# A two-layer block on one core: from three stages over all groups to one staggered turn per group

### What does this kernel compute?

```python
# mixing layer (per image, L = 256 positions)
u = _ln_c(x);  xbcdt = u @ W_in                     # 64 -> 128 + 16 + 16 + 8
dt = softplus(xbcdt[..., 160:] + dt_bias)           # 8 heads
V_scaled = V * (dt * -exp(A_log))[..., None]        # V = xbcdt[..., :128]
KV = einsum('bls,blhp->bhsp', B_ssm, V_scaled)      # over the whole image
y = einsum('bls,bhsp->blhp', C_ssm, KV) + V * D_param
x = x + (layernorm(y) * gamma + beta) @ W_out       # 128 -> 64
# experts
xf = _ln_t(x);  logits = xf @ Wg + bg
top_w, top_i = top_k(logits, 2);  w = softmax(top_w)
for e in range(8):                                  # all 8 experts are computed for all positions
    h = gelu(xf @ W1[e] + b1[e])                    # 64 -> 256
    out += w_dense[:, e:e+1] * (h @ W2[e] + b2[e])  # 256 -> 64
x = x + out
```

### Which lines change?

The three loops become one loop of turns from g = -4 to 7. In the turn of g the engines do the experts of g, the routing of a = g+1, the mixing of b = g+2, the input product and softplus of c = g+3, and the first norm and transposes of d = g+4; what lies outside 0 to 7 is left out, so the first four turns have no experts. All that is not an expert product shares PSUM banks 6 and 7: the input product is cut into three parts (3, 3 and 2 tiles), and y is computed for one image at a time in a single bank. Softplus is evaluated once for each group in place of once for all, the second norm moves from two turns ahead of its experts to one, and the buffers hold one to three groups in place of eight.

```diff
...
-        ut = sb("ut", [P, GROUPS * GT], F16)
-        v = sb("v", [P, GROUPS * GT])
-        v_lo = sb("v_lo", [P, GROUPS * GT], F16)
-        bd = sb("bd", [P, GROUPS * TILES, BD])
-        b_hi = sb("b_hi", [P, GROUPS * TILES, D_STATE], F16)
-        b_lo = sb("b_lo", [P, GROUPS * TILES, D_STATE], F16)
+        ut = [sb(f"ut{i}", [P, GT], F16) for i in range(3)]
+        v = [sb(f"v{i}", [P, GT]) for i in range(2)]
+        v_lo = sb("v_lo", [P, GT], F16)
+        bd = sb("bd", [P, TILES, BD])
+        b_hi = sb("b_hi", [P, TILES, D_STATE], F16)
+        b_lo = sb("b_lo", [P, TILES, D_STATE], F16)
...
+        shared = [bank(6), bank(7)]
+        PARTS = ((0, 3), (3, 6), (6, 8))
+        VBD_BANK = (0, 1, 1)
+
+        def vbd_p(part):
+
+            n = PARTS[part][1] - PARTS[part][0]
+            return shared[VBD_BANK[part]][:, 0:n * VBD].rearrange("p (t n) -> p t n", n=VBD)
+
+        kv_p, kg_p, yo_p = shared[0][:, 0:P], shared[0][:, P:P + RG], shared[0]
+        rg_p = banks[3][:, :].rearrange("p (k n) -> p k n", k=2)[:, :, 0:IMAGES // 2 * RG]
+        ut_p, xt_p = shared[1].bitcast(F16), shared[1].bitcast(F16)
+        logits_p, wdt_p, sum_p = shared[1], shared[1], shared[1]
         z_p = [banks[1], banks[0]]
...
+            def turn(g):
+                a, d = g + 1, g + 4
                 for p in range(EXPERTS):
-                    e = p - 4
-                    if e >= 1:
-                        add_expert(pool, g, e)
-                    if e < 0 and g > 0:
-                        add_expert(pool, g - 1, e + EXPERTS)
-                    if p == STATS and g < GROUPS - 2:
-                        scales(g + 2)
-                if last:
+                    if p >= 5 and has(g):
+                        add_expert(pool, g, p - 4)
+                    if p < 4 and has(g - 1):
+                        add_expert(pool, g - 1, p + 4)
+                    if p == 0 and has(a):
+                        finish_mix(a)
+                    if p == 1 and has(a):
+                        scales(a)
+                    if p == 5 and has(d):
+                        scales_in(d)
+                    if p == 7 and has(d):
+                        low_half(d)
+                        add_bw(d)
+                if g == GROUPS - 1:
                     for e in range(4, EXPERTS - LATE):
                         add_expert(pool, g, e)
 
@@ -424,40 +412,57 @@
             for to, of in small:
...
+            def copy_vbd(g, part):
+
+                act.wait_ge(S["vbd_psum"], 3 * g + part + 1)
+                if part == 0 and g > 0:
+                    act.wait_ge(S["b_split"], g)
+                if part == 0 and g > 1:
+                    act.wait_ge(S["kvt_psum"], g - 1)
+                t0, t1 = PARTS[part]
+                act.activation(v[g % 2][:, t0 * P:t1 * P].rearrange("p (t n) -> p t n", n=P),
+                               vbd_p(part)[:, :, 0:D_INNER], ACT.Copy, scale=1.0 / WSCALE)
+                act.activation(bd[:, t0:t1, :], vbd_p(part)[:, :, D_INNER:VBD], ACT.Copy,
+                               scale=1.0 / WSCALE).then_inc(S["vbd_sbuf"], 1)
+
+            def softplus(g):
+
+                act.wait_ge(S["zneg_ready"], g + 1)
+                act.activation(ez[:, :, :], zneg[:, :, :], ACT.Exp).then_inc(S["ez_ready"], 1)
+                act.wait_ge(S["ez_ready"], g + 1)
+                if g > 0:
+                    act.wait_ge(S["dt_ready"], g)
+                act.activation(lz[:, :, :], ez[:, :, :], ACT.Ln, bias=1.0).then_inc(S["lz_ready"], 1)
+
...
+            def turn(g):
+                a, b, c, d = g + 1, g + 2, g + 3, g + 4
+                for p in range(EXPERTS):
+                    if p == 3 and has(c):
+                        softplus(c)
+                    if has(g):
+                        for unit in range(HALVES * p, HALVES * (p + 1)):
+                            gelu(g, unit)
+                    if p == 0 and has(c):
+                        copy_vbd(c, 0)
+                    if p == 1 and has(c):
+                        copy_vbd(c, 1)
+                    if p == 1 and has(b):
+                        copy_kvt(b)
+                    if p == 2 and has(b):
+                        copy_kg(b)
+                    if p == 2 and has(c):
+                        copy_vbd(c, 2)
+                    if p == 3 and has(a):
+                        flip_out(a)
+                    if p >= 4 and has(b):
+                        squares(b, p - 4)
+                    if p == 6 and has(a):
+                        tanh_of(a)
+                        copy_wdt(a)
+                    if p == 7 and has(d):
+                        copy_ut(d)
...
+            def vbd_of(g, part):
+
+                if part == 0:
+                    pe.wait_ge(S["ut_sbuf"], g + 1)
+                    if g == 0:
+                        pe.wait_ge(vbd_split, 1)
+                    elif g == 1:
+                        pe.wait_ge(S["vbd_sbuf"], 3)
+                    else:
+                        pe.wait_ge(S["o_copied"], IMAGES * (g - 1))
+                if part == 2:
+                    pe.wait_ge(S["vbd_sbuf"], 3 * g + 2)
...
-            def y_of(g, b, first):
+            def y_of(g, b):
 
                 if b == 0:
                     pe.wait_ge(S["rg_sbuf"], g + 1)
-                if not first:
-                    pe.wait_ge(S["o_copied"], IMAGES * g + b + 1 - IMAGES)
+                else:
+                    pe.wait_ge(S["o_copied"], IMAGES * g + b)
                 for j in range(TPI):
                     t = TPI * b + j
...
                 pe.wait_ge(S["xs_ready"], g + 1)
-                if g > 0:
-                    pe.wait_ge(S["xt_sbuf"], g)
-                if g > 2:
-                    pe.wait_ge(S["out_ready"], g - 2)
+                if g < GROUPS - 1:
+                    pe.wait_ge(S["rg_sum"], g + 2)
+                else:
...
+            def turn(g):
+                a, b, c, d = g + 1, g + 2, g + 3, g + 4
+                if g == 0:
                     pe.wait_ge(w_split, 1)
-                    pe.wait_ge(S["rg_sum"], GROUPS)
-                    logits_of(0)
-                    pe.wait_ge(S["o_copied"], IMAGES * GROUPS)
-                pe.wait_ge(S["xt_sbuf"], g + 1)
+                    pe.wait_ge(prep_act, PREP_B1_S)
+                if has(g):
+                    pe.wait_ge(S["xt_sbuf"], g + 1)
                 for p in range(EXPERTS):
-                    for r in ((0, 1) if first else () if last else (g + 1,)):
-                        if r > 0 and p == logits_at(r):
-                            logits_of(r)
-                        if p == logits_at(r) + 2:
-                            flip_gates(r)
-                    if p == FINAL and not first:
+                    if has(g):
+                        first_products(g, p, g == 0)
+                    if p == 0 and has(c):
+                        vbd_of(c, 0)
+                    if p == 1 and has(b):
+                        kv_of(b)
+                    if p == 2 and has(b):
+                        rg_of(b, 0)
+                    if p >= 4 and has(b):
+                        y_of(b, p - 4)
+                    if has(g) and p >= BEHIND:
+                        second_product(g, p - BEHIND)
+                    elif has(g - 1) and p < BEHIND:
+                        second_product(g - 1, p - BEHIND + EXPERTS)
+                    if p == 0 and has(c):
+                        vbd_of(c, 1)
+                    if p == 1:
+                        if has(b):
+                            kg_of(b)
+                        if has(c):
+                            vbd_of(c, 2)
+                    if p == 2 and has(b):
+                        rg_of(b, 1)
+                    if p == 3 and has(a):
+                        flip(a)
+                    if p == 4 and has(a):
+                        logits_of(a)
+                    if p == 5 and has(g - 1):
                         flip_sum(g - 1)
-                    if p == FLIP and g < GROUPS - 2:
-                        flip(g + 2)
-                    first_products(g, p, first)
-                    if p >= BEHIND:
-                        second_product(g, p - BEHIND)
-                    elif not first:
-                        second_product(g - 1, p - BEHIND + EXPERTS)
-                if last:
+                    if p == 6 and has(a):
+                        flip_gates(a)
+                    if p == 7 and has(d):
+                        transposes(d)
...
+            def turn(g):
+                a, b, c, d = g + 1, g + 2, g + 3, g + 4
+                if g == 0:
                     dve.wait_ge(b2_loaded, 32)
                 for p in range(EXPERTS):
-                    e = p - BEHIND - 1
-                    if e >= 0:
-                        weigh(g, e)
-                    elif g > 0:
-                        weigh(g - 1, e + EXPERTS)
-                    for r in ((0, 1) if first else () if last else (g + 1,)):
```

(196 more changed lines are left out.)

262 lines of the change are left out of this document (132 added, 130 removed).

### Where does the old version spend its time?

The page is one execution under the profiler, slowest core; times in us unless marked ns, Lnnn a source line. Parts: engine busy times, 40 slices in busy tenths (PEclk is TensorE's granted clock), DMA queues, the critical chain, the costliest instruction groups (busy, mean ns, idle before and its releaser), DMA issues.

```text
span 367.6 us, 6155 instructions
## 1 busy us (share of the span) xinstructions
PE 298.7 (81%) x2116; PEld 135.5 (37%) x2116; DVE 218.1 (59%) x668; ACT 198.4 (54%) x381; POOL 159.1 (43%) x131
## 2 busy tenths in 40 slices
PE   0456563696764468799999999999999999999993
PEld 0345452585653432233333333333333333323331
DVE  5599926967479741937547556556556566322323
ACT  1244454134553596275665666566566566666560
POOL 4487760018778840442433433434344343144131
PEclk9999999999699599899999999999999999999998
DMA  7560000000000002537343442243332252354200
GB/s 211 115 90 2 0 2 1 2 2 0 0 3 0 0 3 75 159 59 167 90 96 73 93 96 71 59 130 70 95 102 65 57 131 74 52 132 82 56 2 29
DMA packets 47263, 23.36 MB, mean 64 GB/s; under 512 B 6896, under 2 KB 46464, under 8 KB 47232
## 3 DMA queue, kind: packets, MB, share of 16 engines
q1 hardware_dynamic: 46032, 22.84, 26.8%
q10 hardware_dynamic: 1200, 0.13, 0.3%
HBM read 20.59 MB, written 2.36 MB: 62 GB/s over the span
## 4 chain that ended last, share of the span: by engine, by line
PE 56%; DVE 3%; issue 1%; ACT 0%; DVEq 0%
PE bank L693 30%; PE bank L681 22%; PE bank L726 1%; PE bank L651 1%; PE bank L710 1%; PE bank L719 1%; DVE wy L1011 0%; DVE acc L260 0%; DVE hw L998 0%; DVE gate L994 0%; DVE idx L982 0%; DVE out_s L1020 0%; DVE top L975 0%; DVE wd L1001 0%; DVE hw L999 0%
## 5 line engine op out<-in xcount | busy, mean ns | idle before, releaser
L542 ACT ACTIVATE v<-bank,b_c 128x1024 f32<-128x1024 f32 x128 | 137.0, 1110 | 71.1 <-PE bank L681 71.1
L693 PE MATMUL bank<-v,w_s 128*64 128x512 f32 x512 | 123.6, 605 | 1.8 <-DVE wy L1011 1.8
L1011 DVE SCALAR_TENSOR_TENSOR wy<-bank,b_c,v_lo 128x512 f32<-128x512 f32 x64 | 48.0, 751 | 103.5 <-PE bank L693 93.0
L260 POOL TENSOR_TENSOR acc<-acc,wy 128x512 f32<-128x512 f32 x46 | 61.0, 1326 | 100.3 <-DVE wy L1011 100.3
L681 PE MATMUL bank<-xt,w_hi 64*128 64x512 f16 x512 | 77.8, 383 | 1.2 <-ACT v L542 1.1
L693 PEld LDWEIGHTS bank<-v,w_s 128*64 128x64 f32 x512 | 31.4, 136 | 66.2 <-issue 63.1
L681 PE MATMUL bank<-xt,w_lo 64*128 64x512 f16 x256 | 49.1, 380 | 0.0
L681 PEld LDWEIGHTS bank<-xt,w_hi 64*128 64x128 f16 x512 | 19.3, 95 | 48.9 <-ACT v L542 25.3
L381 POOL TENSOR_TENSOR rstd_y<-veps_y,neg_half 128x8 f32<-128x8 f32 x8 | 18.4, 2303 | 37.9 <-DVE veps_y L952 37.9
L376 POOL TENSOR_TENSOR rstd<-veps,neg_half 128x8 f32<-128x8 f32 x8 | 13.2, 1647 | 32.7 <-DVE veps L780 32.7
L580 PE MATMUL bank<-vbd_hi,ut 128*128 128x152 f16 x64 | 16.6, 330 | 9.9 <-ACT ut L440 9.9
(11 more groups left out here) (124 smaller groups left out, 404.1 us busy)
## 6 DMA issues: line engine op xcount, KB each, us to landing
v_lo<-gates_dram SPq DMA_DIRECT2D x128, 128.0 KB, 4.5
out_dram<-out_s SPq DMA_DIRECT2D x8, 256.0 KB, 4.6
w<-in_L_ffn_W_dram SPq DMA_DIRECT2D x2, 512.0 KB, 5.8
x<-in_x_dram SPq DMA_DIRECT2D x2, 256.0 KB, 3.2
w_s<-in_L_ffn_W_dram SPq DMA_DIRECT2D x1, 512.0 KB, 8.1
gates_dram<-wdt SPq DMA_DIRECT2D x8, 32.0 KB, 1.8
w_vbd<-in_L_conv_W_in_dram ACTq DMA_DIRECT2D x2, 36.0 KB, 3.6
w_vbd<-in_L_conv_W_in_dram ACTq DMA_DIRECT2D x2, 2.0 KB, 5.0
```

The lines of the kernel that those rows point to most:

```text
L260: eng.tensor_tensor(acc[:, :], first[:, :], wy[e % WBUFS][:, :], ALU.add).then_inc(S["acc_added"], 1)
L542: act.activation(h32[c % BUFS], z_p[c % 2][:, :], ACT.Gelu, bias=b1_c[:, c:c + 1], scale=1.0 / WSCALE).then_inc(S["h_ready"], 1)
L693: ins = pe.matmul(y_p[e % 2][k * C:(k + 1) * C, :], w2_s[:, c, :], h32[c % BUFS][:, k * HALF:(k + 1) * HALF], start=(c == HALVES * e), sto ...
L1011: dve.scalar_tensor_tensor(out=wy[e % WBUFS][:, :], in0=y_p[e % 2], scalar=b2_c[:, e:e + 1], in1=gb[e], op0=ALU.add, op1=ALU.mult).then_in ...
```

### How fast was the old version?

| | |
|---|---|
| time, median of 3 runs | 367.77 us (367.39 to 367.84) |
| the profiled execution's own time | 369.52 us |
| its span | 367.6 us |
| PE busy | 298.7 us (81%) |
| PE weight loads | 135.5 us (37%) |
| VectorE (DVE) busy | 218.1 us (59%) |
| ScalarE (ACT) busy | 198.4 us (54%) |
| GpSimd (POOL) busy | 159.1 us (43%) |

### Did it help?

Slower: a run takes 4.5% more time than it did.

The changed kernel takes 382.89 us (median of 4 runs, 382.44 to 387.38) against 367.58 us before; the ratio is 1.0448 with a 95% interval of 1.0368 to 1.0529. It is slower by 15.3 us. The prediction said 374 us with a range of 355 to 391: the direction and the range were right, the size of the loss was forecast at 6 us and is two and a half times that. The profiled execution took 382.6 us with a span of 380.8 us. The profiled execution of the kernel before took 369.5 us, 2 us above its median, so the two traces are 13.2 us apart where the medians are 15.3 us apart.

What follows compares the result with a forecast made beforehand. The prediction took the experts, with TensorE fully busy, to set the end. From 367.8 us it summed - 46 + 35 + 13 + 12 + 5 - 13 to 374 us, range 355 to 391.

Steps and rivals of the forecast that it cites:

- Experts earlier: Start of the experts at 131.25 us: group 0 alone needs about 85 us through the four earlier turns, a gain of 46 us.
- Moved TensorE work: KV, y, input product, transposes and f32 products enter a full TensorE: about 6.5 us per group, 35 us for 4 to 6 groups.
- Wait of rg for the copy of kg: `rg_of` behind the first products waits for both gelus and the copy of kg: about 2 us in six turns, 12 us.
- Table loads of softplus: Softplus in every turn swaps ScalarE tables ahead of the gelus: about 2.7 us of stall in each of five turns, 13 us.
- Overlap: Stalls on the engines that overlap each other: 13 us taken off the sum.
- The gate chain and VectorE's load in one step: VectorE's second norm beside softplus inputs, and tanh and gate copy blocking ScalarE within one step: 5 us in sum, partly hidden.

### Why the size was wrong: the gate chain, and a clock that was not in the sum

**Main cause.** In the changed kernel the experts start 48.6 us earlier, but everything that was moved behind that start costs 61.8 us. By the traces the 61.8 us are 36.5 us of TensorE work that now stands between expert products, 19.1 us more of waits in TensorE's program order (25.0 us after: 13.2 for the gates, 10.3 for kg, 1.5 for kvt; 5.9 us before), and about 6 us of matmuls at the lower clock, as estimated below. The largest of the waits is one misplaced instruction: a tanh of 0.25 us on ScalarE. With it moved ahead of the two gelus of its step the kernel took 369.06 us instead of 382.9. Against the kernel before, timed beside each, the loss fell from 15.3 to 2.1 us: that one instruction is nearly the whole loss, but without it the change still gains nothing.

**Experts earlier, forecast 46 us: right.** The prediction estimated that group 0 needs 85 us through all stages. The gelu table is loaded at 82.64 us instead of 131.25, 48.6 us earlier. The 85 us were estimated without a sum of parts, so that they came so near is luck in part.

**Moved TensorE work, forecast 35 us at 6.5 us a full turn: right.** In turns 2 to 3 of the changed trace, at full clock, the matmuls of one group hold TensorE for: y four times 0.44 us, input product 1.37, KV 0.69, the product with kvt 0.42, rg 1.71, transposes 0.55; together 6.5 us. The parts fall away as groups run out: 4.58 us (KV, kvt, rg, y) x 6 + 1.37 x 5 + 0.55 x 4 = 36.5 us. Two errors cancel in the forecast's 6.5 us: at 0.08 us each the 24 matmuls of KV were priced at 1.9 us and take 0.69, and y, input product, KV and transposes together came to 5.0 us, which left 1.5 us for the f32 products, where rg and kvt take 2.1. It is cheap for so many matmuls because they follow each other without waits; the page's busy column, which for the y products alone gives 15.8 + 15.6 us for all groups, would have priced them at 3.9 us a group instead of 1.76. (The matmuls of these two groups overlap each other, so their sum counts time twice.)

**Wait of rg for the copy of kg, forecast about 2 us in six turns, 12 us: right as a wait, wrong as a price.** Five waits of 1.78 us and one of 1.42 stand there, 10.3 us. But with rg moved behind the second product, where no such wait exists, the kernel took 379.85 us, only 3.0 us less: TensorE then waited 1.9 us a turn for VectorE, which runs the softplus inputs, the second norm and the rg constant back to back. In sum 10.3 us of waits went and 7.6 us came. The wait was one of several of nearly the same length side by side.

**Table loads of softplus, forecast 2.7 us in five turns, 13 us: wrong in this order of the work.** They are there, three of 1.28 us a turn, but TensorE waits for no gelu behind them. With Exp and Ln replaced by Copy (softplus left out) the kernel took 380.55 us, 2.3 us less, and TensorE's waits were the same. With rg moved as well it took 378.76 us, where the move of rg alone gave 379.85. The prediction compared them with the 1.15 us that ScalarE has free in a step without extra work. In the changed step 2 TensorE spends another 1.78 us in the wait for kg and 1.71 us in rg, and 0.55 us in transposes at the end of step 3, so ScalarE has that much more time. The term is not zero by nature: with rg and the softplus inputs moved later, the kernel took 397.86 us with the loads and 373.96 us without, 24 us apart.

**Overlap, forecast -13 us: near what was needed, by luck.** The prediction gave no reason for its size, and it happens to cancel the softplus term, which cost nothing behind the start of the experts. That is why the sum was no worse. Net of it the prediction had 35 + 12 + 5 = 52 us behind that start, against 61.8 measured. Taken away together, the wait for kg and the table loads gave 4.1 us, and not the 12 us that the two terms come to net of the overlap.

**The gate chain and VectorE's load in one step, forecast 5 us together and partly hidden: the step that failed.** TensorE's waits for the gates alone sum to 13.2 us from turn 0 on. VectorE's load was no part of it: TensorE waited for its rg sum in no turn with experts, and only when rg was moved did that cost 1.9 us in four turns. The prediction saw that tanh and the copy of the gates now share a step, and did not follow the chain: gap ready at 186.86 us, tanh at 193.22 because gelus and squares come first in ScalarE's program, five operations of VectorE to 195.9, then the transpose, which stands in TensorE's program directly ahead of the next expert's first product. In the kernel before, the tanh stood ahead of the gelus of its step and the transpose one step behind it, and from turn 1 on TensorE did not wait for the gates. That chain should have been written down from the durations of its instructions: two gelus, squares, tanh, gates against one step of TensorE.

**What was not in the sum: the clock.** The prediction put it at nothing. Before, the granted clock behind the start of the experts was 0.50 in one stretch, from 154.2 to 157.7 us, behind a wait of 2.19 us that ended at 154.28 us, and 1.00 from there until the experts end. In the changed kernel it was 0.50 from 60 to 75 us, where TensorE is busy for 6.44 of 15 us, and until 88.0 us, five microseconds into the expert products; the first twelve products of the first expert took 2.74 us instead of 1.47. (0.50 is the lower of the two levels, 1.2 and 2.4 GHz.) It was 0.50 again from 91.5 to 94.8, from 156.3 to 159.6 and from 197.3 to 200.6 us, the last two less than 2 us behind a wait of 2.48 us for the gates; a second product there took 2.95 instead of 1.94 us. Stretches of the changed kernel (busy time of PE, PEld, DVE, ACT and POOL, granted clock, DMA share, GB/s), then one of the kernel before:

```profile
84.00:87.00 3.00, 3.00 (x20) 1.70 (x16) 1.23 (x10) 2.61 (x4) 1.62 (x2) 0.50 0.79 171
157.00:159.00 2.00, 2.00 (x12) 0.73 (x8) 2.00 (x3) 1.83 (x3) 1.66 (x2) 0.50 0.11 25
198.00:200.00 2.00, 2.00 (x8) 0.82 (x8) 2.00 (x2) 1.84 (x7) 2.00 (x2) 0.50 0.02 7
...
155.00:157.00 2.00, 2.00 (x12) 0.61 (x8) 1.97 (x4) 0.86 (x1) 0.70 (x1) 0.50 0.05 15
```

An estimate of what that costs: if work at 0.50 takes twice its time, half of TensorE's busy time in these stretches is lost, 7.7 us in the changed kernel and 1.7 us before, 6.0 us more. With 36.5 and 19.1 us that makes 61.6 of the 61.8 us. The low clock does not follow each such wait: behind the one that ended at 236.44 us the clock was 1.00. No run changes the clock alone, so its cost is read from the traces and not isolated.

### What carries over to other kernels?

When stages are folded into one loop whose bottleneck engine is already full, sum up the start that is gained and the work that is moved first (here -48.6 and +36.5 us: a gain), and then follow every cross-engine chain that has to close within one step, instruction by instruction in each engine's program order; one 0.25 us instruction behind two gelus cost 13 to 14 us, and the waits and the lower clock that were left took the rest of the gain. Waits that stand side by side are worth only the difference to the next one: taking one away gave 3 us of 10, and a cost that is hidden in one order (table loads, about 2 us) can be 24 us in another, part of it through the clock. So after each removal read the list of waits again before pricing the next.

### What did the runs show of the hardware?

Table loads: three loads and two activations follow each other in 4.43 us in the changed kernel.

```profile
174.16 1.28 ACT L451 ACT_TABLE_LOAD   x1
175.46 0.26 ACT L451 ACTIVATE ez<-zneg 128x64 f32<-128x64 f32 x1
175.73 1.28 ACT L455 ACT_TABLE_LOAD   x1
177.03 0.26 ACT L455 ACTIVATE lz<-ez 128x64 f32<-128x64 f32 x1
177.30 1.28 ACT L520 ACT_TABLE_LOAD   x1
178.59 2.12 ACT L520 ACTIVATE h<-bank,b_c 128x1024 f32<-128x1024 f32 x2
```

Each load is followed by its function 0.01 to 0.02 us after its end. The Trainium skill, "ScalarE: Activation LUTs", section "What ACT_TABLE_LOAD costs", gives about 1283 ns for the load, with which the trace agrees, and about 1380 ns of drain on top for every switch; no such drain is to be seen here, where a switch costs 1.28 us, and the measurement decides.

VectorE beside GpSimd: the product `hw<-hot,gate` of 128 x 64 elements took 1.28 us in turns 1 to 3 and 0.22 to 0.23 us in the others. In turn 2 it ran from 194.22 to 195.50 us, and GpSimd's two adds from 192.75 to 195.42 us, the second from 194.2 us on:

```profile
192.75 2.67 POOL L256 TENSOR_TENSOR acc<-acc,wy 128x512 f32<-128x512 f32 x2
```

It ended when they did, so 1.07 us of those three waits of 2.48 us come from there (in the turns in which it took 0.22 us, 4 and 5, the wait was 1.41 us). The Trainium skill, "SBUF — State Buffer", section "Who interferes with whom", says that a VectorE instruction with two inputs in SBUF contends with a GpSimd instruction that reads SBUF and that the one that comes later blocks; the trace agrees: the product started behind the second add, at 194.22 us, and took 1.28 us instead of 0.22.
